# A Mamba block and a channel-mix layer on one core: six of VectorE's B products per unit become three double ones

### What is the reference?

```python
xz = jnp.einsum('bld,ed->ble', x, in_proj_w)
xin, z = jnp.split(xz, 2, axis=-1)
xc = jax.nn.silu(_causal_depthwise_conv(xin, conv_w, conv_b))
dbl = jnp.einsum('bld,ed->ble', xc, x_proj_w)
dt, Bm, Cm = jnp.split(dbl, [DT_RANK, DT_RANK + D_STATE], axis=-1)
dt = jax.nn.softplus(jnp.einsum('blr,dr->bld', dt, dt_proj_w) + dt_proj_b)
# _selective_scan(u = xc, dt, A, Bm, Cm, D):
dA = jnp.exp(dt[..., None] * A)
dBu = (dt * u)[..., None] * Bm[:, :, None, :]
_, h = jax.lax.associative_scan(combine, (dA, dBu), axis=1)   # h = dA * h + dBu
y = jnp.einsum('blds,bls->bld', h, Cm) + u * D
# and then
y = y * jax.nn.silu(z)
return jnp.einsum('bld,ed->ble', y, out_proj_w)
```

### What does the change do?

VectorE makes the B products of states 4 and 5, 10 and 11, 14 and 15 in one operation of 2048 elements per partition each, from unit 1 on, 45 such pairs in all: `dtu_ps` is read twice with a broadcast over the two states, and the two B rows of a load are broadcast over the halves. The pair of states 4 and 5 is made at step 2 of its unit (before: one product at step 2, one at step 3), that of 10 and 11 at step 8 (before: steps 8 and 9), that of 14 and 15 at step 13 (before: steps 12 and 13), each ahead of the step's scans. The ring of `dbu` gets six buffers. State 11 of unit 1, which was made at step 24 by an entry of its own, belongs to a pair made at that step.

```diff
@@ -25,12 +25,13 @@
 LAG = 3
 DBU_AHEAD = 2
 SPREAD = 2
-FIRST_MADE_AT = {0: 0, 1: 1, 2: 2, 4: 3, 5: 4, 7: 5, 9: 5, 13: 9, 23: 19, 27: 24}
+FIRST_MADE_AT = {0: 0, 1: 1, 2: 2, 4: 3, 5: 4, 7: 5, 9: 5, 13: 9, 23: 19}
 KEEP_BUSY = {2: 5, 3: 2}
 POOL_AHEAD = 4
 POOL_STATES = (0, 3, 6, 8, 12)
 H_RING = 5
-DBU_RING = 5
+DBU_RING = 6
+DVE_PAIRS = {4: 2, 10: 2, 14: 1}
 PROD_RING = 4
 BC_RING = 4
 PER_GROUP = 2
@@ -129,9 +130,18 @@
     return [made for made in range(max(t, 0), t + POOL_AHEAD + 1) if at(made) == t and made < STEPS and by_pool(made)]
 
 
+def paired(made):
+
+    first = made - made % 2
+    return first if made >= S and first % S in DVE_PAIRS else None
+
+
 def dve_makes_at(t):
-    at = lambda made: FIRST_MADE_AT.get(made, made - DBU_AHEAD)
-    return [made for made in range(max(t, 0), t + 2 * DBU_AHEAD + 1) if at(made) == t and made < STEPS and not by_pool(made)]
+    def at(made):
+        first = paired(made)
+        return FIRST_MADE_AT.get(made, made - DBU_AHEAD) if first is None else first - DVE_PAIRS[first % S]
+    makes = [made for made in range(max(t, 0), t + 2 * DBU_AHEAD + 1) if at(made) == t and made < STEPS and not by_pool(made)]
+    return [(made, 1 if paired(made) is None else 2) for made in makes if paired(made) in (None, made)]
 
 
 def by_pool(t):
@@ -810,15 +820,21 @@
                     last = nc.vector.bn_stats(bn[:, (col + j) // 2, :], src[:, j:j + 2, :].rearrange("p j d -> p d j"))
                 last.then_inc(semaphore, 1)
 
-            def make_dbu(t):
+            def make_dbu(t, count):
                 b_ready(dve, t)
                 if t < SPREAD:
                     dve.wait_ge(dtu_made, 1)
                 else:
                     dve.wait_ge(dtu_copied, t // S + 1)
-                wait(dve, scanned, 2 * (t + 1 - DBU_RING))
-                nc.vector.tensor_tensor(dbu[:, t % DBU_RING], dtu[:] if t < SPREAD else dtu_ps[:], b_row(t),
-                                        ALU.mult).then_inc(dbu_dve, 1)
+                wait(dve, scanned, 2 * (t + count - DBU_RING))
+                if count == 1:
+                    nc.vector.tensor_tensor(dbu[:, t % DBU_RING], dtu[:] if t < SPREAD else dtu_ps[:], b_row(t),
+                                            ALU.mult).then_inc(dbu_dve, 1)
+                else:
+                    rows = bc[:, t // PER_GROUP % BC_RING, 0].unsqueeze(2).to_broadcast([P, count, HALVES, L])
+                    nc.vector.tensor_tensor(dbu[:, t % DBU_RING:t % DBU_RING + count],
+                                            dtu_ps[:].unsqueeze(1).to_broadcast([P, count, HALVES, L]), rows,
+                                            ALU.mult).then_inc(dbu_dve, count)
 
             def side_work(t, slot):
                 u = unit_at("gate_y", t, slot)
@@ -913,8 +929,8 @@
                 if t == 1:
                     dve.wait_ge(filled[bank_of("taps1", 0)], count_of("taps1", 0))
                 side_work(t, 0)
-                for made in dve_makes_at(t):
-                    make_dbu(made)
+                for made, count in dve_makes_at(t):
+                    make_dbu(made, count)
                 for half in range(HALVES):
                     if 0 <= t < STEPS:
                         if half == 0:
```

### What does the profiler show before the change?

The page is one execution under the profiler, slowest core; times in us unless marked ns, Lnnn a source line. Parts: engine busy times, 40 slices in busy tenths (PEclk is TensorE's granted clock), DMA queues, the critical chain, the costliest instruction groups (busy, mean ns, idle before and its releaser), DMA issues.

```text
span 892.7 us, 9275 instructions
## 1 busy us (share of the span) xinstructions
PE 831.3 (93%) x2462; PEld 397.6 (45%) x2462; DVE 870.4 (97%) x920; ACT 719.3 (81%) x1233; POOL 843.9 (95%) x416
## 2 busy tenths in 40 slices
PE   8989989999999999999999999999999999988996
PEld 5434434453444445344343444445344453433543
DVE  6999999999999999999999999999999999999997
ACT  5887868878888887888788888887888788877786
POOL 2999999999999999999999999999999999999994
PEclk9999999999999999999999999999999999998999
DMA  4645456464555565655565655565564555555521
GB/s 130 221 153 191 144 154 201 143 206 151 188 180 166 178 191 165 197 170 179 164 195 166 197 172 165 181 187 175 182 176 162 169 171 166 166 179 162 180 70 36
DMA packets 58965, 150.16 MB, mean 168 GB/s; under 512 B 5498, under 2 KB 22946, under 8 KB 58914
## 3 DMA queue, kind: packets, MB, share of 16 engines
q1 hardware_dynamic: 54098, 143.78, 49.8%
q0 software_dynamic: 3168, 5.77, 3.6%
q10 hardware_dynamic: 1648, 0.03, 0.1%
HBM read 138.55 MB, written 5.24 MB: 161 GB/s over the span
## 4 chain that ended last, share of the span: by engine, by line
DVE 36%; issue 20%; ACT 14%; POOL 11%; PE 10%; DMA 7%; DVEq 0%; POOLq 0%; ACTq 0%; SPq 0%
DVE h L927 24%; POOL prod L425 7%; DVE dbu L820 7%; DMA bc<-bc_scratch 6%; PE y_acc L1103 5%; ACT da L737 3%; PE misc L1189 3%; POOL dbu L436 3%; ACT hn L544 2%; DVE bn L810 2%; ACT L560 2%; ACT dt L513 2%; ACT xz L685 1%; DVE yg L831 1%; ACT L564 1%
## 5 line engine op out<-in xcount | busy, mean ns | idle before, releaser
L425 POOL TENSOR_TENSOR prod<-h,bc 128x1024 f32<-128x1024 f32 x253 | 598.8, 2433 | 29.5 <-DVE h L927 29.5
L927 DVE TENSOR_TENSOR_SCAN h<-da,dbu 128x512 f32<-128x512 f32 x512 | 593.3, 1202 | 7.2 <-ACT da L737 5.3
L1103 PE MATMUL y_acc<-prod,ident 128*128 128x512 f32 x1020 | 481.3, 602 | 24.8 <-POOL prod L425 24.7
L737 ACT ACTIVATE da<-dt,neg_a 128x512 f32<-128x512 f32 x512 | 348.2, 686 | 145.4 <-DVE h L927 144.0
L1103 PEld LDWEIGHTS y_acc<-prod,ident 128*128 128x128 f32 x1020 | 184.8, 191 | 261.0 <-issue 175.5
L820 DVE TENSOR_TENSOR dbu<-dtu_ps,bc 128x1024 f32<-128x1024 f32 x178 | 213.4, 1200 | 3.2 <-DMA bc<-bc_scratch 2.9
L436 POOL TENSOR_TENSOR dbu<-dtu,bc 128x1024 f32<-128x1024 f32 x76 | 184.4, 2427 | 0.0
L1189 PE MATMUL misc<-hT,tap_wT 128*128 128x512 f32 (+1 forms) x240 | 115.9, 597 | 6.4 <-ACT hT L513 4.6
L1189 PEld LDWEIGHTS misc<-hT,tap_wT 128*128 128x128 f32 x240 | 44.4, 190 | 67.7 <-issue 49.3
L1142 PE MATMUL misc<-xz,xp_wT 128*128 128x512 f32 x60 | 29.7, 617 | 11.3 <-ACT gates L693 11.0
L444 POOL TENSOR_TENSOR dtu<-dt,xz 128x1024 f32<-128x1024 f32 x15 | 35.5, 2364 | 0.0
(11 more groups left out here) (194 smaller groups left out, 739.7 us busy)
## 6 DMA issues: line engine op xcount, KB each, us to landing
bc<-bc_scratch SPq DMA_DIRECT2D x127, 1024.0 KB, 5.4
xr<-in_L_attn_x SPq DMA_DIRECT2D x16, 256.0 KB, 3.0
out<-o SPq DMA_DIRECT2D x15, 256.0 KB, 2.3
x<-xr POOLq DMA_DIRECT2D x11, 256.0 KB, 7.3
o<-x POOLq DMA_DIRECT2D x11, 256.0 KB, 7.4
bc_scratch<-low SPq DMA_DIRECT2D x16, 64.0 KB, 4.9
bc<-bc_scratch SPq DMA_DIRECT2D x1, 512.0 KB, 3.9
h<-in_L_attn_in_proj_w SPq DMA_DIRECT2D x2, 128.0 KB, 3.7
```

Of the source, the lines that this page charges most:

```text
L425: nc.gpsimd.tensor_tensor(prod[:, t % PROD_RING], h[:, t % H_RING], c_row(t), ALU.mult).then_inc(prod_made, 1)
L737: nc.scalar.activation(da[:, half], dt[:, u % 2, half], ACT.Exp, scale=neg_a[:, half, s:s + 1]).then_inc(da_made, 1)
L927: nc.vector.tensor_tensor_scan(h[:, t % H_RING, half], da[:, half], dbu[:, t % DBU_RING, half], 0.0, ALU.mult, ALU.add).then_inc(scanned, 1)
L1103: last = nc.tensor.matmul(y_acc[:, half], ident[:], prod[:, t % PROD_RING, half], start=False, stop=(s == S - 1 or (t, half) == (STEPS - 2 ...
```

### How fast was the old version?

| | |
|---|---|
| median of 3 runs | 894.67 us |
| profiled execution, its own time | 894.63 us |
| span of the profile | 892.7 us |
| VectorE (DVE) busy | 870.4 us, 97%, 920 instructions |
| GpSimd (POOL) busy | 843.9 us, 95%, 416 instructions |
| TensorE (PE) busy | 831.3 us, 93% |
| ScalarE (ACT) busy | 719.3 us, 81% |
| VectorE scans (L927) | x512, 593.3 us; 7.2 us idle before them, 5.3 us of it for `da` |
| VectorE B products (L820) | x178, 213.4 us; 3.2 us idle before them, 2.9 us of it for the load of `bc` |
| GpSimd C products (L425) | x253, 598.8 us; 29.5 us idle before them, all for `h` |
| loads of `bc` | 1024 KB each, 5.4 us in the median from issue to landing |

### Did it help?

Slower: a run takes 1.0% more time than it did.

The changed kernel takes 903.99 us, median of 4 runs (903.06 to 905.26), against 894.80 us for the kernel before in the same comparison: the ratio is 1.0101, 95% interval 1.0083 to 1.0118. It is slower by 9.2 us. The profiled execution took 903.78 us, its span is 902.0 us.

The account below looks back on a forecast made before the run. It took the round GpSimd, load, VectorE to bound the kernel: 21.1, 5.7 to 6.2, and 26.0 plus 1.0 us make 53.8 to 54.3 against 53.4, losing 6 to 13 us over some 14 units: 902 us, range 895.5 to 907.5.

Parts of the forecast that it names:

- The main cause: At step 8 the pair puts state 11's product ahead of state 8's scans; GpSimd's state 8 moves back by 1.1 us.
- GpSimd is tied to VectorE at state 8 once per unit: GpSimd runs out of scanned states; its product of state 8 had waited 0.33 us for h, then none through state 13.
- the delay comes back to VectorE through the load of the rows of B and C: State 13's product frees the buffer for the next unit's states 4 and 5; that load also moves back by 1.1 us.
- The sum, 53.8 to 54.3 us a unit in place of 53.4: Round of GpSimd's work, load and VectorE's work; 0.4 to 0.9 us lost in each of some 14 units.
- The part on VectorE: From the product for state 4 to the end of state 8's scans: 26.0 us, now 1.0 us more.
- The way from the product of state 13 to the pair: From the end of GpSimd's product of state 13 to the landed load: 5.7 to 6.2 us.
- the pairs of steps 2 and 13 delay nothing that is waited for: On VectorE, the pairs made at steps 2 and 13 hold back no product that another operation waits for.
- nothing of the 2.5 us saved would be left: 45 pairs on VectorE give back 2.5 us of overhead, of which nothing is left where the round binds.
- The saving itself: Two VectorE products in a row start 1.12 us apart, an estimated 0.05 us of it overhead; 45 pairs save 2.5 us.

### Why was the prediction right, and what it missed?

It forecast a slower kernel, 902 us, and 903.99 us was measured. The main cause is the one that it named: the pair of states 10 and 11 puts the product of state 11 ahead of state 8's scans, and GpSimd, which has run out of scanned states just there, gets state 8 about 1.1 us later. Moving that one product in the kernel before, with no double operation at all, made it 903.45 us; leaving out that one pair and keeping the 30 others made it 895.68 us, the time of before.

- *That GpSimd is tied to VectorE at state 8 once per unit*: shown. Its wait for state 8 grew from 0.33 to 1.42 us in the round at 420 us, and its wait for `h` over the run from 29.5 to 38.0 us, 0.6 us a unit, as much as a unit became longer.
- *That the delay comes back to VectorE through the load of the rows of B and C, whose buffer the product of state 13 frees*: shown. VectorE waits for it in 11 places in place of 5, and with a fifth buffer for those rows in the changed kernel, so that no load waits for state 13, the time fell from 903.99 to 898.05 us. The round is 21.06 us on GpSimd, 6.42 us to the pair of states 4 and 5, 26.84 us on VectorE, 54.32 us in all.
- *The sum, 53.8 to 54.3 us a unit in place of 53.4*: a unit takes 54.00 us. Two terms were off and partly cancelled, which is luck. The part on VectorE was to grow by 1.0 us and grew by 0.74 us (26.10 to 26.84 us, up to the start of GpSimd's product), in part since the longer pair covers a wait for `da` that stood ahead of state 8's scans (0.17 us by the profile). The way from the product of state 13 to the pair was put at 5.7 to 6.2 us and is 6.0 to 6.4 us in the eleven rounds in which VectorE waits for the load; the rows read for the prediction gave 6.2 and 7.4 us, and the 5.7 us stood on none of them. The 14 rounds between the first and the last gating product account for 7.0 of the 9.3 us between the spans (752.9 against 745.8 us); the first gating product comes 1.8 us later, 1.1 us of it because the pair of step 2 now stands ahead of it, and the part behind the last is 0.5 us longer.
- *That the pairs of steps 2 and 13 delay nothing that is waited for*: wrong as said, though it cost no time. The pair of states 4 and 5 at step 2 puts the gating product back, and TensorE waited for that product for 11.9 us over the run where it had waited 1.1 us. With these two pairs and without that of states 10 and 11 it waited 11.3 us, and the kernel took 895.68 us, as before.
- *That nothing of the 2.5 us saved would be left*: right for the change, and more widely than the prediction said. The 30 pairs that delay nothing gave nothing either (895.68 against 895.71 us), since the round through the load already bound the kernel before: with five buffers for those rows and no other edit it took 891.40 against 895.04 us.
- *What the prediction missed*: a second branch from the same delay. TensorE waits for GpSimd's product of state 9, works on for 16.1 us without a gap up to the second half of the gate `z`, ScalarE takes the gate out of PSUM ahead of the exponential of step 1, and VectorE's scan waits 1.1 us for it. It is the largest new wait of the profile (5.3 to 16.6 us), and it is not what sets the time. With the gate computed ahead of TensorE's add of state 13 in the changed kernel, the same pair of states 4 and 5 started at 455.19 us, where it had started at 455.18 us, and the kernel took 908.98 us, longer and not shorter (in its profile 3.8 us of that are three rounds in which TensorE's matmuls were slow). The load ends last and takes over whatever this branch leaves (0.69 us of waiting became 1.78 us). Only with the load out of the way does it bind: the change with five buffers for the rows of B and C took 898.05 us, and with five buffers and the early gate 888.99 us.

The Trainium skill ("Perfetto Trace Analysis", Identifying the Most-Contended Engine) says to optimize the engine of the highest occupancy first. That engine is VectorE here, and the change did take 2.9 us off its busy time, but the kernel became 9.2 us slower, so the measurement decides against reading the rule alone. The Trainium skill ("Perfetto Trace Analysis", Optimization Strategy) adds that one gap repeated on the engine that should be saturated can mean too few buffers for the next tile; the trace agrees, since a fifth buffer removed all waits for the load and brought the changed kernel from 903.99 to 898.05 us. The equally regular 1.1 us for `da` stayed; it went when the gate was computed earlier, not by a buffer.

The saving itself was a little smaller than forecast: a double product and the next operation are 2.19 us apart in the mean of 45 (423.07 to 425.26 us is one), two single ones 2 x 1.116 = 2.23 us. That is 0.04 us a pair, 1.8 us in all, where the prediction had 2.5 us (45 times its rounded 0.05 us is 2.3 us). The Trainium skill ("VectorE: DVE Perf Modes", the TRN2 errata) says of operations that read SBUF, as these do for `bc`, that a large tile pays the fixed latency once where small ones pay it each; the trace agrees in direction, with these 0.04 us.

### What carries over to other kernels?

When two engines of nearly equal load feed each other through rings, find the step at which the consumer has run dry and follow what its later work frees: an operation put ahead of the producer's output at that step lengthens the whole round, even if the producer does less in all. Merging operations moves the later one forward, so ask of each pair whose input it now stands in front of; here two of three pairs cost no time and one cost 9 us. And the largest new wait of a profile need not be the cause: if a second wait follows within a few operations, add the two, and look at which release ends last.

### What did the runs show of the hardware that was not expected?

- TensorE's granted clock can fall in a kernel in which it is 92% busy. After a gap of 2.37 us in front of its matmuls of `diag_d`, in the changed kernel with the second half of the gate computed earlier, four of them took 2.95 us where they take 1.96 us, and the granted clock of those 6 us was 0.72 (0.50, the 1.2 GHz level, from 464 to 466 us). Behind gaps of 2.01 and 1.95 us in two other units they took 3.65 and 3.44 us, again at a granted clock of 0.50; behind gaps of 0.92 to 1.34 us at the same place in eleven units of the change they took 1.95 or 1.96 us. The gap alone does not decide: behind gaps of 2.14, 2.26 and 2.28 us the four took 1.95 or 1.96 us too. The Trainium skill ("TensorE: Matmul & The Clock Gate", What's actually happening) says that activity releases a throttle between 1.2 and 2.4 GHz; the trace agrees as far as it goes, with a granted clock of 0.50 while these matmuls were slow, and only behind gaps of 1.95 us or more.
- VectorE's product of 2048 elements, with one operand broadcast from PSUM over two states and the other over two halves, keeps its rate: 2.28 us on average against 1.20 us for 1024 elements.
